# The last products of the MLP in quarters, and PSUM rings that run on from batch to batch

**Profiler page.** How to read it: one execution, slowest core, us unless ns; L and a number is a source line. 1 busy time by engine, 2 the same in 40 slices (tenths; PEclk the granted TensorE clock), 3 DMA queues, 4 the chain that set the end, 5 groups by cost and what they waited for, 6 DMA issues and landing times. The chain is left out here.

```text
span 2045.0 us, 34433 instructions
## 1 busy us (share of the span) xinstructions
PE 1926.4 (94%) x12468; PEld 1330.6 (65%) x12468; DVE 1538.4 (75%) x3854; ACT 1170.9 (57%) x2210; POOL 670.2 (33%) x766
## 2 busy tenths in 40 slices
PE   3999999999999999999999899999999999999997
PEld 2888888888888888888888634444444444444434
DVE  5766776767676776677666788888888888888881
ACT  2444444444444444444444268878778888877874
POOL 2423433343333432343323133333333333333311
PEclk9999999999999999999999879999999999999998
DMA  3000000000000000000100222222222222222210
GB/s 128 7 11 1 11 11 11 11 1 12 11 12 1 12 11 11 1 12 11 37 6 1 72 78 84 84 83 80 79 84 84 84 84 84 84 82 73 75 43 11
DMA packets 49992, 85.81 MB, mean 42 GB/s; under 512 B 6752, under 2 KB 11104, under 8 KB 49760
## 3 DMA queue, kind: packets, MB, share of 16 engines
q1 hardware_dynamic: 47920, 81.85, 12.6%
q10 hardware_dynamic: 1904, 1.78, 0.3%
HBM read 49.26 MB, written 34.87 MB: 41 GB/s over the span
## 5 line engine op out<-in xcount | busy, mean ns | idle before, releaser
L1479 DVE TENSOR_REDUCE b_nm<-b_MX 128x1 f32<-128x512 f32 x1024 | 650.6, 684 | 90.6 <-PE b_MX L1594 81.9
L1371 ACT ACTIVATE b_pr<-b_ST 128x512 f32<-128x512 f32 x1024 | 550.4, 601 | 156.9 <-PE b_ST L1581 155.0
L514 ACT ACTIVATE s<-G 128x512 f32<-128x512 f32 x306 | 182.7, 597 | 350.8 <-PE G L834 348.0
L839 PE MATMUL Y<-w_wd,h 128*128 128x128 f32 x2448 | 329.1, 277 | 17.5 <-DVE h L677 16.2
L668 DVE TENSOR_TENSOR su<-U,s 128x512 f32<-128x512 f32 x272 | 187.1, 688 | 191.8 <-PE U L834 112.8
L839 PEld LDWEIGHTS Y<-w_wd,h 128*128 128x128 f32 x2448 | 305.7, 192 | 33.3 <-DVE h L677 24.0
L1594 PE MATMUL b_MX<-b_kt,b_qt 32*128 32x512 f32 x768 | 260.1, 501 | 6.6 <-DVE b_nm L1479 3.6
L1581 PEld LDWEIGHTS b_ST<-b_qt,b_kt 32*128 32x128 f32 x768 | 94.6, 182 | 228.1 <-ACT b_pr L1371 122.0
L1581 PE MATMUL b_ST<-b_qt,b_kt 32*128 32x512 f32 x768 | 233.7, 496 | 2.6 <-ACT b_pr L1371 1.4
L677 DVE TENSOR_TENSOR h<-C,su 128x512 f32<-128x512 f32 x272 | 188.1, 691 | 9.3
L832 PE MATMUL G<-xh,w_wgh 128*128 128x512 f32 x306 | 145.4, 475 | 0.0
(11 more groups left out here) (295 smaller groups left out, 3676.9 us busy)
## 6 DMA issues: line engine op xcount, KB each, us to landing
b_kt<-staging SPq DMA_DIRECT2D x48, 256.0 KB, 3.3
b_qt<-staging SPq DMA_DIRECT2D x48, 256.0 KB, 3.5
staging<-e_khi SPq DMA_DIRECT2D x32, 256.0 KB, 2.9
staging<-e_qhi SPq DMA_DIRECT2D x32, 256.0 KB, 3.1
xin<-in_x SPq DMA_DIRECT2D x17, 256.0 KB, 2.8
mid<-xo SPq DMA_DIRECT2D x16, 256.0 KB, 2.0
staging<-e_klo SPq DMA_DIRECT2D x16, 256.0 KB, 3.0
staging<-e_qlo SPq DMA_DIRECT2D x16, 256.0 KB, 3.0
```

What stands on the lines that cost most here:

```text
L514: nc.scalar.activation(sbuf_s[n % 2][:], G[n % 2][:], ACT.Silu).then_inc(act_done.sem, 1)
L839: mm = pe.matmul(bank[:, t], hid[:, t], wd, start=(first and t == 0), stop=True, skip_group_check=True)
L1371: nc.scalar.activation(pr[k % 2][:, j], bank[:].rearrange("p a b -> p (a b)"), ACT.Exp, scale=SM_SCALE).then_inc(used["st"].sem, 1)
L1479: nc.vector.tensor_reduce(nm[g % 2][:, c:c + 1], bank[:].rearrange("p a b -> p (a b)"), AX.X, ALU.max).then_inc(used["mx"].sem, 1)
```

**Starting point.**

| | before |
|---|---|
| time, median of 3 runs | 2044.38 us (2044.07 to 2046.92) |
| profiled execution, its own time | 2047.08 us |
| span in the profile | 2045.0 us |
| busy share TensorE, VectorE, ScalarE, GpSimd | 94%, 75%, 57%, 33% |
| maxima (L1479), 1024 times | 650.6 us busy, 684 ns each |
| exponentials (L1371), 1024 times | 550.4 us busy, 601 ns each |

**Reference program.**

```python
def _L1_attn_ref(x, ln_scale, ln_bias, wq, wk, wv):
    xn = _layernorm(x, ln_scale, ln_bias)
    q, k, v = ...                      # xn @ wq, wk, wv, 16 heads of 8
    scores = jnp.einsum('bhid,bhjd->bhij', q, k)
    probs = jax.nn.softmax(scores / jnp.sqrt(jnp.float32(HIDDEN_DIM)), axis=-1)
    out = jnp.einsum('bhij,bhjd->bhid', probs, v)
    return out.transpose(0, 2, 1, 3).reshape(bs, sl, -1) + xn

def _L1_ffn_ref(x, w1, b1, w2, b2):
    h = jax.nn.relu(jnp.einsum('bsd,dw->bsw', x, w1) + b1)
    return jnp.einsum('bsw,wd->bsd', h, w2) + b2
...
    x = x + _L1_attn_ref(_layernorm(x, axis=-1), ...)
    x = x + 0.5 * _L1_ffn_ref(_layernorm(x, axis=-1), ...)
    return x
```

**Patch.**

- y is made in four pieces of one token tile each instead of two of two tiles, and VectorE finishes each with an operation half as long.
- kp, qp and ft take banks of ST, where ScalarE's exponentials are. The four g take banks of MX. ScalarE still reads all of them. v stays in ST.
- A tile's bank follows from its place in a ring that is counted on over the batches. The MX ring had 78 places for 4 banks, so that at the change of batch the count began again at bank 0 two places early. It has 81 places now and doesn't begin again. The ST ring has 68 for 3 banks (69 before).
- The next batch's input moves from steps 3, 4, 5, 7 to 0, 1, 4, 5. The maxima's transposes (nm) come in mid step, after the product with v. g begins one step after ft instead of two. ot(-1,3) moves from step 1 to 2, the other ot to steps 4, 8, 12.
- VectorE's statistics of the batch after next move from steps 13 to 15 to steps 1, 9 and 13, those for the MLP from 3, 4, 5 to 5 and 6.

```diff
+MID = {1: [("nm", 0, 1)], 5: [("nm", 0, 2)], 9: [("nm", 0, 3)], 13: [("nm", 1, 0)]}
 SMALL = [
-    [], [("nm", 0, 1), ("ot", -1, 3)], [], [("xt", 1, 0)],
-    [("kp", 1, 0)], [("nm", 0, 2), ("qp", 1, 0)], [("ot", 0, 0)], [("v", 1, 0)],
-    [("ft", -1, 0)], [("nm", 0, 3), ("ot", 0, 1)], [("g", -1, 0)], [("g", -1, 1)],
-    [("g", -1, 2)], [("nm", 1, 0), ("g", -1, 3)], [("ot", 0, 2), ("y", -1, 0)], [("y", -1, 1)]]
-FOR_ACT = ("v", "g")
+    [("xt", 1, 0)], [("kp", 1, 0)], [("ot", -1, 3)], [],
+    [("qp", 1, 0), ("ot", 0, 0)], [("v", 1, 0)], [], [],
+    [("ft", -1, 0), ("ot", 0, 1)], [("g", -1, 0)], [("g", -1, 1)], [("g", -1, 2)],
+    [("g", -1, 3), ("ot", 0, 2)], [("y", -1, 0)], [("y", -1, 1)], [("y", -1, 2), ("y", -1, 3)]]
+FOR_ACT = ("v", "ft", "kp", "qp")
+STATS_NEXT = {1: (0, 1), 9: (2, 3), 13: ()}
+STATS_LAST = {5: (0, 1, 2, 3), 6: ()}
...
-IN_ACT = FOR_ACT + BY_BOTH + BY_POOL + ("nm",)
+IN_ACT = ("v", "g", "nm") + BY_BOTH + BY_POOL
 
 
 def ahead_of(k):
@@ -1038,8 +1041,11 @@
 ST_RING, MX_RING = [], []
 for _k, _small in enumerate(SMALL):
     _rel, _s = ahead_of(_k)
-    ST_RING += [("st", 0, _k * HG + _j) for _j in range(HG)] + [one for one in _small if one[0] in FOR_ACT]
-    MX_RING += [("mx", _rel, _s * HG + _j) for _j in range(HG)] + [one for one in _small if one[0] not in FOR_ACT]
+    for _half, _more in ((0, MID.get(_k, [])), (2, _small)):
+        ST_RING += [("st", 0, _k * HG + _half + _j) for _j in range(2)]
+        MX_RING += [("mx", _rel, _s * HG + _half + _j) for _j in range(2)]
+        for _one in _more:
+            (ST_RING if _one[0] in FOR_ACT else MX_RING).append(_one)
 ST_PLACE = {one: _p for _p, one in enumerate(ST_RING)}
 MX_PLACE = {one: _p for _p, one in enumerate(MX_RING)}
 
...
-        per = {"st": UNITS, "mx": UNITS, "kp": 1, "qp": 1, "ot": GRP, "nm": GRP, "ft": 1, "g": FT, "y": 2, "xt": 1,
+        per = {"st": UNITS, "mx": UNITS, "kp": 1, "qp": 1, "ot": GRP, "nm": GRP, "ft": 1, "g": FT, "y": T, "xt": 1,
...
-        def bank_of(name, rel, n):
-            if name in FOR_ACT:
-                return ST[ST_PLACE[name, rel, n] % ST_BANKS]
-            return MX[MX_PLACE[name, rel, n] % MX_BANKS]
+        def spot(B, name, rel, n):
+
+            if name == "st" or name in FOR_ACT:
+                return B.number * len(ST_RING) + ST_PLACE[name, rel, n]
+            return B.number * len(MX_RING) + MX_PLACE[name, rel, n]
+
+        def bank_of(B, name, rel, n):
+            if name == "st" or name in FOR_ACT:
+                return ST[spot(B, name, rel, n) % ST_BANKS]
+            return MX[spot(B, name, rel, n) % MX_BANKS]
 
...
-                bank = ST[ST_PLACE["st", 0, u] % ST_BANKS]
+                bank = bank_of(B, "st", 0, u)
                 nc.scalar.activation(pr[k % 2][:, j], bank[:].rearrange("p a b -> p (a b)"),
                                      ACT.Exp, scale=SM_SCALE).then_inc(used["st"].sem, 1)
 
...
                 elif name == "y":
-                    half = slice(2 * n, 2 * n + 2)
                     dve.wait_ge(made["y"].sem, C.at(made["y"], n + 1))
                     dve.wait_ge(xfb_ready.sem, C.at(xfb_ready, 1))
-                    if not C.first and not C.start:
+                    if n == 0 and not C.first and not C.start:
                         dve.wait_ge(stored[p].sem, C.at_own(stored[p], 0))
-                    nc.vector.scalar_tensor_tensor(out=res[p][:, half], in0=m[:, 0:2], scalar=0.5, in1=xfb[:, half],
+                    nc.vector.scalar_tensor_tensor(out=res[p][:, n], in0=m[:, n], scalar=0.5, in1=xfb[:, n],
                                                    op0=ALU.mult, op1=ALU.add).then_inc(used["y"].sem, 1)
 
             def side(B, k):
                 prv, ahead = B + -1, B + 2
-                if ahead.exists and not ahead.first and k in (13, 14, 15):
+                if ahead.exists and not ahead.first and k in STATS_NEXT:
                     p = ahead.parity
-                    if k == 13:
+                    if k == min(STATS_NEXT):
                         dve.wait_ge(loaded[p].sem, ahead.at_own(loaded[p], 16))
-                    if k < 15:
-                        if k == 13:
-                            dve.wait_ge(mv_ready["1"].sem, ahead.at(mv_ready["1"], 0))
-                        stats("1", x[p], (0, 1) if k == 13 else (2, 3))
-                    else:
+                        dve.wait_ge(mv_ready["1"].sem, ahead.at(mv_ready["1"], 0))
+                    stats("1", x[p], STATS_NEXT[k])
+                    if k == max(STATS_NEXT):
                         dve.wait_ge(rs_ready["1"].sem, ahead.at(rs_ready["1"], 0))
                         dve.wait_ge(xn_ready.sem, ahead.at(xn_ready, 0))
                         total("1")
-                if prv.mlp and k in (3, 4, 5):
-                    if k == 3:
+                if prv.mlp and k in STATS_LAST:
+                    if k == min(STATS_LAST):
                         dve.wait_ge(xf_ready.sem, prv.at(xf_ready, 1))
                         if not prv.start:
                             dve.wait_ge(mv_ready["f"].sem, prv.at(mv_ready["f"], 0))
-                    if k < 5:
-                        stats("f", xf, (0, 1) if k == 3 else (2, 3))
-                    else:
+                    stats("f", xf, STATS_LAST[k])
+                    if k == max(STATS_LAST):
                         if not prv.start:
                             dve.wait_ge(zf_ready.sem, prv.at(zf_ready, 0))
                         total("f")
...
-            def wait_bank(B, ring, banks, place):
-
-                at, q = B, place
-                while not at.before:
-                    if q >= banks:
-                        q -= banks
-                    else:
-                        at, q = at + -1, max(v for v in range(len(ring)) if v % banks == place % banks)
-                    name, rel, n = ring[q]
-                    other = at + rel
-                    if other.has(name):
-                        pe.wait_ge(used[name].sem, other.at(used[name], n + 1))
+            def wait_bank(B, name, rel, n):
+
+                ring, banks = (ST_RING, ST_BANKS) if name == "st" or name in FOR_ACT else (MX_RING, MX_BANKS)
+                at = spot(B, name, rel, n) - banks
+                while at >= -len(ring):
+                    batch, place = at // len(ring), at % len(ring)
+                    last, last_rel, last_n = ring[place]
+                    other = B + (batch - B.number + last_rel)
+                    if other.has(last):
+                        pe.wait_ge(used[last].sem, other.at(used[last], last_n + 1))
                         return
+                    at -= banks
 
...
                     pe.wait_ge(used["g"].sem, C.at(used["g"], FT))
-                    for t in range(2):
-                        for f in range(FT):
-                            mm = pe.matmul(m[:, t], hid[f][:, 2 * n + t], w["w2"][:, f], start=(f == 0),
-                                           stop=(f == FT - 1), skip_group_check=True)
+                    for f in range(FT):
+                        mm = pe.matmul(m[:, n], hid[f][:, n], w["w2"][:, f], start=(f == 0), stop=(f == FT - 1),
+                                       skip_group_check=True)
...
                             weighted(B + -1, STEPS - 1)
                         elif j == 1:
                             weighted(B, k - 1)
+                        if j == 1:
+                            for name, r, n in MID.get(k, []):
+                                small(B, r, name, n)
                     for name, r, n in SMALL[k]:
                         small(B, r, name, n)
```

More of the change, by code:

```diff
@@ L1245, in batch_steps @@
                     p = prv.parity
-                    sp.wait_ge(used["y"].sem, prv.at(used["y"], 2))
+                    sp.wait_ge(used["y"].sem, prv.at(used["y"], T))
                     rows = md[batches - 1 + PAD] if prv.start else od[prv.number]
@@ L1328, in small @@
                 act.wait_ge(made[name].sem, C.at(made[name], n + 1))
-                m = bank_of(name, rel, n)
+                m = bank_of(B, name, rel, n)
                 if name == "xt":
@@ L1386, in batch_steps @@
                             weights_out(B, k // T - 1)
+                        if j == 1:
+                            for name, rel, n in MID.get(k, []):
+                                small(B, rel, name, n)
                     for name, rel, n in SMALL[k]:
@@ L1477, in maximum @@
                 c = t * HG + j
-                bank = MX[MX_PLACE["mx", rel, u] % MX_BANKS]
+                bank = bank_of(B, "mx", rel, u)
                 nc.vector.tensor_reduce(nm[g % 2][:, c:c + 1], bank[:].rearrange("p a b -> p (a b)"), AX.X,
@@ L1529, in small @@
                     return
[L1530 to L1534, removed]
+                wait_bank(B, name, rel, n)
+                m = bank_of(B, name, rel, n)
                 if name in ("kp", "qp"):
@@ L1578, in scores @@
```

(10 more changed lines are left out.)

**Predicted.** No single engine was taken to fill the back; TensorE, VectorE and ScalarE take turns at being last. Gains of 0.9 and 0.5 less 0.4 us gave 1.0 us a batch, 15 us over 16 batches: 2029 us, between 2008 and 2048.

**Effect.** Change in run time: -2.5%.

| | before | after |
|---|---|---|
| time, median | 2045.65 us | 1994.3 us |
| ratio | | 0.9746, 95% interval 0.9729 to 0.9763 |
| span of the profiled execution | 2045.0 us | 1993.0 us |

The change made the kernel 2.5% faster, 51 us. I had forecast 15 us. (The time of before differs a little from the one above, as it is the median of one run more.)

A forecast was written before the change was run, and what follows sets the result against it.

The forecast's parts named there:

- the seam between batches: Change of batch in the back: VectorE idles 1.6 us; 0.9 us a batch taken back there and at the first y.
- the k and q tiles: VectorE's ring: these tiles no longer hold a bank while ScalarE copies them twice, about 0.5 us a batch gained.
- crowding: Cost in steps 4 and 5, counted with g one step behind ft: 0.4 us a batch in all.
- The steps it called crowded: Step 4, with qp beside ot and the output copy, and step 5, with doubled statistics; within a 0.4 us cost.
- The step with the doubled statistics: Step 5 of a batch, where VectorE's statistics double; part of the 0.4 us a batch cost.
- the wait for the low part of the MLP's input: g one step behind ft, whose two copies and GpSimd subtraction about fill that step; within the 0.4 us cost.
- the ring that begins again: At the change of batch, VectorE idles behind a ring restarting with banks in use; part of the 0.9 us gain.
- the lumps of y: A y of 1.95 to 2.05 us during which TensorE hands out no score tile; part of the 0.9 us gain.
- The strongest way to the other side: g's wait for ft's low part holds TensorE 1.2 us a batch, crowded steps 0.5 more: 2049 us; slower overall 0.17.

**Why the prediction had the direction and missed the size.**

**What the time came from.** The kernel after takes 0.9746 of the time of before, 51 us less, and no operation became faster (a maximum 684 and 683 ns, an exponential 601 and 606 ns). The main cause is the order: with banks and choice of ring already as in the kernel after, but the old order and y in halves, the time was still 0.9911 of before. The remaining 1.65 points, 34 of the 51 us, came with the new order and the quarters. Within them, moving the maxima's transpose into mid step, away from the attention output's transpose, took the old order from 0.9911 to 0.9841, 14 us; putting the attention output's transposes back into their old steps cost the kernel after 9 us (0.9792); y in halves cost it 7 us (0.9782). The new order also ended TensorE's waits for transfers, which made the batches of the kernel before uneven (51.64 us without a long one, 52.19 on average, about 9 us of the 51): the four kernels measured with the old order have them, the five with the new order don't. These pieces partly stand for each other, so they can't all be added: with the maxima's transposes put back at the step's end, the kernel after lost nothing (0.9745).

**Why order is worth so much.** A light step took 2.67 us, though TensorE's own work in it was 1.87 us. There a loop through the three banks of the exponentials set the pace: one exponential (0.60 us), the score matmul that waits for its bank, the product with v behind it, the next scores and their exponential take 2.66 us together. In it the score matmul waited 0.38 to 0.45 us for the exponential, and ScalarE 0.59 us for the next scores. VectorE was nearly as full, with eight maxima in 5.08 us over two such steps. A small piece in such a step is nearly free (with a transpose of the attention output 2.73 us, with one of the MLP's first products 2.76), while in a step already long by TensorE's own work it costs its full length. The old order put 1.95 us of y behind a transpose in one step and 2.05 in the next (4.24 and 4.43 us), while steps 0, 2, 3 and 6 took 2.67 to 2.85 us. And where two pieces stood together that both take a bank of VectorE's ring of four, the two maxima tiles behind them had to wait for the last maxima, TensorE's following product with v slipped, and ScalarE idled 1.15 us. Those steps took 3.33 us and fell to 2.96 and 3.08 when one piece was moved by half a step.

**The step that failed.** The prediction looked for gain at the seam between batches and in the k and q tiles, and entered the new order only as a cost, 0.4 us a batch for crowding. That term had the wrong sign: the new order without the quarters was worth about 1.29 points, 26 us or 1.6 us a batch. The steps it called crowded were hardly so: the query's product with an attention transpose beside it took 3.19 us, and 3.19 without. The step with the doubled statistics took 3.57 us, of which 1.87 + 1.39 + 0.21 = 3.47 are TensorE's own, with v and a transpose of the maxima. The one cost that came as told was the wait for the low part of the MLP's input, which held the first g by 0.28 us a batch. What the prediction lacked are the steps with a transpose of the maxima (nm) and one of the attention output (ot) together: at 3.33 us they stood in the trace of before, beside steps of 2.67 us, and weren't priced. It also had no term for the waits for transfers.

**The seam and y.** The prediction took 0.9 us a batch for the ring that begins again and the lumps of y. The ring alone, with nothing else changed, gave 0.5% (0.9948), 0.78 us a batch, of which 0.58 in the step of the second y (4.43 to 3.85 us) and most of the rest in shorter waits for transfers, which vary from batch to batch. The quarters gave 0.59 us a batch in the new order. Together they measured 1.2 to 1.4 us against 0.9, right in kind and a quarter to a third too small.

**The choice of ring.** Half a microsecond a batch was forecast, from the k and q tiles. The choice of ring, added to rings that run on, gave 0.46 us a batch and 0.37%. That the sum came near is luck, as its parts were others. k and q gave 0.38, the MLP's first products 0.93, and 0.84 were given back in steps with v, with the MLP's input and with nm before g. The gain of g is a loop that I hadn't seen: with a g in ScalarE's ring of three banks a step took 3.09 us, without it 2.76, and with g alone put back in the kernel after two of its steps went to 3.10 and 3.09 again. In the timelines the loop is two exponentials (1.09 us), the second score matmul that waits for them, the product with v behind it, and the next pair of scores, 3.10 us in all.

**The strongest way to the other side** was the wait for the low part of the MLP's input, put at 1.2 us a batch. From 1340 to 1900 us it measured 3.4 us in 12 waits, 0.28 us a batch:

```profile
PE b_MX L1519 <- POOL b_fl L1291: 3.4, 12, 0.3
```

This line of the waits of the kernel after gives the sum, the count and the longest, 0.3 us.

**What stays open.** The earlier input, the new steps of the statistics and g one step behind ft were not tried apart. Subtracting all the others from the gain (by ratios 0.9841 - 0.9746 = 0.95 points, less 0.36 for the quarters and 0.46 for the attention transposes' steps) leaves them 0.13 points, but that is no measure of them, as the pieces depend on each other. With the old order and the maxima's transposes in mid step, the batches with a wait for a transfer still made the mean 50.28 - 49.88 = 0.40 us longer, about 6 us in all; in the kernel after there were none. They stayed away when g's ring, the halves of y, mid step or the steps of the attention transposes were put back one at a time, which points to one of these three. The earlier input is the likely one, as the data waited for near step 8 are made from it; this is not shown.

**What to carry to other kernels.**

When several engines pass tiles through small rings in one fixed order, measure each step of the loop, subtract the busiest engine's own work, and put small pieces where there is time left. A list of such steps showed here at once what shares of busy time (97% before and after) hid. Look at single turns of the loop as well as at their mean: 51.6 us in half of them and up to 54.15 in others was the sign of waits for transfers. Count, for each pair of tiles behind a cluster of small pieces, whose reader must be done before its bank is free: two pieces in one ring of four cost 0.25 to 0.37 us a step in the old order, and held up a third engine. Where a ring's places aren't a multiple of its banks, count them on over the turns of the loop: a restart two places early cost 0.58 us a turn.

**What the runs showed of the hardware.**

Four score matmuls of 32 rows each started within 0.01 us of each other, at 1660.72 to 1660.73, and the next piece could begin 0.43 us later. The Trainium skill, in "TensorE: Matmul & The Clock Gate", "Part 3: Packing small matmuls — row/col tiling", says that small matmuls on different 32-row groups run concurrently in the same array, and the trace agrees. The Trainium skill's page "TensorEngine Tiling (Array Packing)", under "Gotcha 1: PSUM Pressure", says that different row tiles write to different PSUM banks, and that row tiling raises the pressure on PSUM. The trace agrees as well: the same four matmuls came at 1660.80, 1661.02, 1661.02 and 1661.62 in the kernel before, when their banks weren't free. I had not expected how far missing banks pull such a group apart, 0.82 us from the first start to the fourth, while TensorE's busy share still reads 97%.
